# Turning inputs, z and outputs as 64-row tiles in one block, and giving each attention tile two PSUM banks by parity

**Profiler page.** The page is one execution under the profiler, slowest core; times in us unless marked ns, Lnnn a source line. Parts: engine busy times, 40 slices in busy tenths (PEclk is TensorE's granted clock), DMA queues, the critical chain, the costliest instruction groups (busy, mean ns, idle before and its releaser), DMA issues. The chain is left out here.

```text
span 421.6 us, 14510 instructions
## 1 busy us (share of the span) xinstructions
PE 396.5 (94%) x5363; PEld 269.9 (64%) x5363; DVE 336.6 (80%) x717; ACT 302.8 (72%) x658; POOL 289.7 (69%) x284
## 2 busy tenths in 40 slices
PE   4979998999999999999999999999999999999994
PEld 2656665556766767676666566666767767665563
DVE  4777887899799999899654377898999899864666
ACT  3767877778688878878864247688788878875424
POOL 2586888998888788877715346677777777761425
PEclk9998999999999999999999999999999999999999
DMA  7840000000000000000000000000000000000012
GB/s 192 306 111 3 2 5 2 3 2 2 11 12 9 15 9 8 12 13 9 8 9 14 0 2 2 9 9 8 15 9 8 15 10 8 14 6 14 7 37 64
DMA packets 21059, 10.45 MB, mean 25 GB/s; under 512 B 13252, under 2 KB 20224, under 8 KB 20992
## 3 DMA queue, kind: packets, MB, share of 16 engines
q1 hardware_dynamic: 20384, 9.32, 8.1%
q10 hardware_dynamic: 608, 0.21, 0.2%
HBM read 6.38 MB, written 1.05 MB: 18 GB/s over the span
## 5 line engine op out<-in xcount | busy, mean ns | idle before, releaser
L679 PE MATMUL psum<-wqkv_sb,h_t 128*128 128x512 f32 x192 | 93.4, 597 | 0.1
L476 POOL TENSOR_TENSOR qr<-rot 128x1024 f32<-128x1024 f32 x32 | 75.8, 2370 | 21.0 <-DVE rot L2131 16.7
L485 POOL TENSOR_TENSOR qr<-qr,inv 128x1024 f32<-128x1024 f32 x32 | 60.9, 1903 | 28.0 <-ACT inv L1481 28.0
L2139 DVE TENSOR_REDUCE ss<-sq 128x16 f32<-128x1024 f32 x32 | 38.9, 1216 | 14.1 <-ACT sq L1470 14.1
L2159 DVE TENSOR_REDUCE neg_max<-psum 128x4 f32<-128x512 f32 x64 | 41.2, 685 | 5.0 <-PE psum L679 4.0
L679 PE MATMUL psum<-z_t,w_sb 128*128 128x512 f32 (+1 forms) x96 | 44.7, 595 | 0.0
L1497 ACT ACTIVATE probs<-probs 128x512 f32<-128x512 f32 x62 | 38.0, 631 | 7.3 <-DVE probs L2166 6.4
L679 PEld LDWEIGHTS psum<-wqkv_sb,h_t 128*128 128x128 f32 x192 | 31.6, 191 | 17.4 <-issue 17.0
L2131 DVE TENSOR_TENSOR rot<-psum,cos_t 128x1024 f32<-128x1024 f32 x32 | 39.1, 1222 | 2.9 <-PE psum L679 1.9
L1441 ACT ACTIVATE gelu<-psum,columns 128x512 f32<-128x512 f32 (+1 forms) x24 | 16.5, 686 | 34.4 <-PE psum L679 34.4
L2166 DVE TENSOR_TENSOR probs<-psum,neg_max 128x512 f32<-128x512 f32 x62 | 39.7, 680 | 0.2
(11 more groups left out here) (157 smaller groups left out, 929.0 us busy)
## 6 DMA issues: line engine op xcount, KB each, us to landing
wqkv_sb<-in_L_ffn_wqkv SPq DMA_DIRECT2D x1, 1536.0 KB, 10.0
hcat<-middle SPq DMA_DIRECT2D x32, 32.0 KB
hcat<-middle SPq DMA_DIRECT2D x32, 31.8 KB
out_x<-pong SPq DMA_DIRECT2D x7, 128.0 KB, 1.8
x_in<-in_L_attn_x SPq DMA_DIRECT2D x2, 384.0 KB, 4.6
w_sb<-in_L_ffn_w SPq DMA_DIRECT2D x1, 682.0 KB
cos_base<-rotary_cos SPq DMA_DIRECT2D x1, 512.0 KB, 5.2
sin_base<-rotary_sin SPq DMA_DIRECT2D x1, 512.0 KB, 7.0
```

Source lines behind the costliest of these rows:

```text
L476: pool.tensor_tensor(o, a, b[:, :, ::-1, :], ALU.add).then_inc(s["add_ready"], 1)
L485: pool.tensor_tensor(a, a, inv[:, :].unsqueeze(2).to_broadcast([P, 2 * AH, DH]), ALU.mult).then_inc(s["qr_ready"], 1)
L679: return pe.matmul(o, w, m, start=start, stop=stop, skip_group_check=skip)
L2139: dve.tensor_reduce(ss[:, 0:4 * AH:2], sq[:, :].rearrange("p (h e) -> p h e", e=DH), AX.X, ALU.add).then_inc(s["ss_ready"], 1)
```

**Starting point.**

- median of 3 runs: 421.1 us (421.07 to 421.37)
- span of the profiled execution: 421.6 us
- TensorE matmul (PE) busy: 396.5 us (94%)
- VectorE (DVE) busy: 336.6 us (80%)
- ScalarE (ACT) busy: 302.8 us (72%)
- GpSimd (POOL) busy: 289.7 us (69%)
- PE waits for ACT's copy of the turned exponentials (`probs_t`): 3.4 us, 6 times
- steps from 172 to 204 us: PE, DVE, ACT, POOL busy of 32 us: 31.88, 29.50, 26.46, 25.26 us

**Reference program.**

```python
def local_attention(q, k, v):            # 8 heads of 64, window 64
    sim = einsum('bhwid,bhwjd->bhwij', bq, look_around(bk))
    sim = where(mask, -max, sim)
    return einsum('bhwij,bhwjd->bhwid', softmax(sim), look_around(bv))

def _layer(x, ...):
    h = shift_token(x)
    q, k, v = split(h @ wqkv, 3)
    q, k = rotary_xpos(l2norm(q) * qs, l2norm(k) * ksc)
    x = x + local_attention(q, k, v) @ wo
    z = layernorm(shift_token(x)) * lg + lb
    a, g = split(z @ w1 + b1, 2)
    return x + (a * gelu(g)) @ w2 + b2
```

**Change tried.** The banks are dealt out anew: `p_vo` moves to bank 1, `p_qk` to banks 2 and 3, and tile n has banks 4 and 5 or 6 and 7 by its parity for its turned queries, its scores, its turned exponentials and its weighed values. In the steps, inputs, z and outputs are turned as two halves of 64 rows, one half into bank 0 and one into bank 1, except for some tiles at the ends of the layers, which keep the 128-row form. The turn of z moves from behind the values of the step to between inputs and outputs, one step later (k-4), and ScalarE's copy of it moves ahead of the exponentials. GpSimd normalises z ahead of `keep_values`. The waits follow the new banks; in the first tiles and the feed-forward part only bank numbers and their waits change.

```diff
-        p_mix, p_qk, p_vo, p_turn, p_sc = (psum[:, i * 512:j * 512] for i, j in ((0, 1), (1, 3), (3, 4), (4, 6), (6, 8)))
+        p_mix, p_vo, p_qk = (psum[:, i * 512:j * 512] for i, j in ((0, 1), (1, 2), (2, 4)))
+        p_tile = [psum[:, i * 512:(i + 2) * 512] for i in (4, 6)]
...
+        def out_bank(t):
+
+            return 3 if t < 5 else 1
+
+        def whole_in(l, n):
+
+            return n < (3 if l else 6)
+
+        def whole_o(l, n):
+
+            return n > NT - 4 or (l == 0 and n < 2)
+
+        def whole_z(n):
+
+            return n > NT - 8
...
-            return ((1, 2), (6, 7), (4, 5), (1, 2))[i] if i < 4 else ((6, 7), (4, 5))[i % 2]
+            return ((2, 3), (4, 5), (6, 7), (2, 3))[i] if i < 4 else ((4, 5), (6, 7))[i % 2]
...
GpSimd:
                     staged(mix_values, k, par, 0)
+                    staged(normalise_z, k, par, -3)
                     staged(keep_values, k, par, 0)
-                    staged(normalise_z, k, par, -3)
...
TensorE, transpose_in:
                     mix_bank_read()
+                    if not whole_in(l, n):
+                        out_bank_read()
                     issued["in"] += 1
-                    pe.transpose(p_mix[:, 0:P], tile_of(stream[l], n), ident).then_inc(s["xtr_done"], 1)
+                    if whole_in(l, n):
+                        pe.transpose(p_mix[:, 0:P], tile_of(stream[l], n), ident).then_inc(s["xtr_done"], 1)
+                        return
+                    in_both[0] = issued["in"]
+                    for w in range(2):
+                        r = slice(w * W, (w + 1) * W)
+                        ins = pe.transpose(bank[w][:, 0:W], tile_of(stream[l], n)[r, :], ident[r, r])
+                    ins.then_inc(s["xtr_done"], 1)
...
transpose_qk:
-                    wait(pe, s["on_ready"], issued["pv"])
-                    wait(pe, s["qkt_ready"], issued["qkt"])
+                    wait(pe, s["on_ready"], N - 1)
...
-                            ins = pe.transpose(p_turn[:, w * 512 + c * W:w * 512 + (c + 1) * W], qr[r, at:at + P], ident[r, r])
+                            ins = pe.transpose(p_tile[par][:, w * 512 + c * W:w * 512 + (c + 1) * W], qr[r, at:at + P], ident[r, r])
...
scores:
-                    wait(pe, s["pt_ready"], N)
...
weigh_values:
-                    wait(pe, s["qkt_ready"], issued["qkt"])
-                    wait(pe, s["on_ready"], issued["pv"])
...
transpose_o:
+                    wait(pe, s["mid_ready"], issued["wo"])
+                    o_both[0] = issued["o"]
                     for c in range(PAIRS):
-                        ins = pe.transpose(p_vo[:, c * P:(c + 1) * P], o_n[:, c * P:(c + 1) * P], ident)
+                        for w in range(2):
+                            r = slice(w * W, (w + 1) * W)
+                            ins = pe.transpose(bank[w][:, P + c * W:P + (c + 1) * W], o_n[r, c * P:(c + 1) * P], ident[r, r])
                     ins.then_inc(s["ot_done"], 1)
...
transpose_z:
+                    for w in range(2):
+                        r = slice(w * W, (w + 1) * W)
+                        ins = pe.transpose(bank[w][:, 3 * P:3 * P + W], zn[r, par * P:(par + 1) * P], ident[r, r])
+                    ins.then_inc(s["zt_done"], 1)
...
attn_step:
                     staged(transpose_in, k, par, 3)
+                    staged(transpose_z, k, par, -4)
                     staged(transpose_o, k, par, -1)
                     staged(project_qk, k, par, 2)
                     staged(transpose_qk, k, par, 1)
                     staged(transpose_probs, k, par, 0)
                     staged(project_o, k, par, -1)
                     staged(project_v, k, par, 1)
-                    staged(transpose_z, k, par, -3)
                     staged(weigh_values, k, par, 0)
...
ScalarE, copy_o_t and attn_step:
+                    act.activation(o_t[:, :].rearrange("p (c i x) -> p i c x", i=2, x=W),
+                                   both(0, P, 3 * P).rearrange("p i (c x) -> p i c x", x=W), ACT.Copy
+                                   ).then_inc(s["ot_ready"], 1)
...
                         staged(copy_h_t, k, par, 3)
+                    staged(copy_z_t, k, par, -4)
                     staged(exponentials, k, par, 0, 0)
...
                     staged(rstd_of_z, k, par, -2)
-                    staged(copy_z_t, k, par, -3)
```

More of the change, by code:

```diff
@@ L251, in block_banks @@
         def block_banks(i):
-            return ((1, 2), (6, 7), (4, 5), (1, 2))[i] if i < 4 else ((6, 7), (4, 5))[i % 2]
+            return ((2, 3), (4, 5), (6, 7), (2, 3))[i] if i < 4 else ((4, 5), (6, 7))[i % 2]
         def product_bank(g, half):
-            return 7 if (g, half) == (NG - 1, 1) else 3
+            return 7 if (g, half) == (NG - 1, 1) else 1
         def added_bank(m, g, half):
-            return 1 + half if (m, g) == (DEPTH - 1, NG - 1) else product_bank(g, half)
+            return 2 + half if (m, g) == (DEPTH - 1, NG - 1) else product_bank(g, half)
         def capped(count, most):
@@ L682, in _, with mix_bank_read @@
             b_xg, b_qk, b_vg = bank[0][:, 0:PW], bank[1], bank[2:4]
-            issued = dict.fromkeys(("x", "gate", "y", "gqk", "vg", "state", "go", "og", "in", "qk", "v", "qkt", "sc", "pt",
-                                    "pv", "o", "wo", "z"), 0)
-            def mix_bank_read():
+            issued = dict.fromkeys(("x", "gate", "y", "gqk", "vg", "state", "go", "og", "in", "v",
+                                    "o", "wo", "z"), 0)
+            in_both, z_both, o_both = [0], [0], [0]
+            def mix_bank_read(beside=()):
                 for product, readers in (("x", ("xnt_ready",)), ("gate", ("kabs_ready", "gmin_ready")), ("y", ("yn_ready",)),
                                          ("in", ("ht_ready",)), ("wo", ("mid_ready",)), ("z", ("z_ready",))):
-                    for reader in readers:
+                    for reader in readers if product not in beside else ():
                         wait(pe, s[reader], issued[product])
+                if "o" not in beside:
+                    wait(pe, s["ot_ready"], o_both[0])
             def combine_gate_weights():
@@ L841, in transpose_o @@
                 wait(pe, s["og2_ready"], t + 1)
+                if out_bank(t) == 1:
+                    wait(pe, s["qg_ready"], NP)
+                    wait(pe, s["kd_ready"], NP)
                 wait(pe, s["v_ready"], issued["vg"])
@@ L848, in transpose_o @@
                 for i in range(2 * B):
-                    ins = pe.transpose(bank[3][:, i * P:(i + 1) * P],
+                    ins = pe.transpose(bank[out_bank(t)][:, i * P:(i + 1) * P],
                                        og2[:, par * VW + i * P:par * VW + (i + 1) * P], ident)
@@ L939, in free_bank, with out_bank_read @@
                         pe.wait_ge(s[ffn], a_layer * l - left)
+                def out_bank_read():
+                    wait(pe, s["vcur_ready"], issued["v"])
+                    wait(pe, s["ot_ready"], issued["o"])
+                    if l == 0:
+                        wait(pe, s["ogt_ready"], issued["og"])
                 def transpose_in(n, par):
@@ L967, in project_qk @@
                         pe.wait_ge(s["gin_ready"], NP)
+                        pe.wait_ge(s["ogt_ready"], 5)
                     free_bank(n, "hid_ready",
@@ L978, in project_v @@
                     wait(pe, s["ot_ready"], issued["o"])
+                    wait(pe, s["ht_ready"], in_both[0])
+                    wait(pe, s["z_ready"], z_both[0])
                     if N < 6:
@@ L981, in project_v @@
                     if N == 0:
-                        pe.wait_ge(s["gin_ready"], NP)
-                        pe.wait_ge(s["v_ready"], NP)
+                        pe.wait_ge(s["qg_ready"], NP)
+                        pe.wait_ge(s["kd_ready"], NP)
                     issued["v"] += 1
@@ L990, in transpose_qk @@
                     wait(pe, s["qr_ready"], N + 1)
-                    wait(pe, s["on_ready"], issued["pv"])
-                    wait(pe, s["qkt_ready"], issued["qkt"])
-                    if N < 3:
+                    wait(pe, s["on_ready"], N - 1)
+                    if n == 1 and l:
+                        pe.wait_ge(s["ffn_ready"], 2 * NG * l)
+                    if N == 1:
+                        pe.wait_ge(s["og1_ready"], NP)
+                        pe.wait_ge(s["osq_ready"], NP)
+                    if N == 0:
                         wait(pe, s["atm_ready"], NP)
@@ L1021, in scores @@
                             mask = masks_bf[r, m * P:(m + 1) * P].unsqueeze(1).to_broadcast([W, PAIRS, P])
[L1022 removed]
+                            mm(p_tile[par][w * W:(w + 1) * W, a * 512:(a + 1) * 512].rearrange("p (c k) -> p c k", c=PAIRS),
                                ident_bf[r, r], mask, start=True, stop=False, skip=True)
@@ L1034, in scores @@
                                     k = blocks[r, own:own + 2]
```

(75 more changed lines are left out.)

6 lines of the change are left out of this document (removed).

**Effect.** Change in run time: +0.95%.

The changed kernel takes 425.47 us (median of 4 runs, 424.27 to 426.53) against 421.18 us for the kernel before; the ratio is 1.0095 with a 95% interval of 1.0077 to 1.0113. It is slower, where faster had been forecast. Some executions of either kernel take about 2 us more than the rest. By their times two of the changed kernel's four runs are of this kind too (426.4 and 426.5 us, against 424.3 and 424.6). So like against like the change costs about 3 us: 424.4 against 421.2 us, and 424.5 against 421.6 us by the spans.

The account below looks back on a forecast made before the run. The prediction took attention steps as bound by busy TensorE and a nearly as tight second ring through VectorE and ScalarE, which would keep most of TensorE's gain. Sum: 421.1 - 3 (25 steps) - 1 (scores' waits) = 417 us, range 413.0 to 420.4.

Parts of the forecast that it names:

- TensorE would gain 0.3 to 0.45 us a step: Attention steps: shorter turns of outputs (0.21 us), input and z (0.1 to 0.25 us) free TensorE, 7 to 10 us in all.
- the spacing inside a long run of sixteen 64-row turns: Output turns on TensorE: sixteen 64-row turns take 0.55 us, so eight need about 0.28 us against 0.49 us before.
- a ring of VectorE and ScalarE: Attention steps: second ring, nearly as tight, keeps its order; TensorE holds it 0.2 us at most; 0.12 us counted, 3 us.
- the ends of the layers would gain 1 us: Mostly at the drains: scores no longer wait for the previous tile's copied turned scores; 3.4 us of waits, 1 us counted.
- the z copy ahead of the exponentials: ScalarE, attention steps: 0.44 us copy delays exponentials by 0.2 us a step beyond earlier output turns' gain; 424 us; slower 0.09.

**Why the prediction was wrong.**

**The main cause.** The kernel became slower, 424.4 us against 421.2, since the change made a block of very short turns behind the scores and put up to 12 wait instructions of TensorE into it (6 ahead of the input, 4 ahead of z, 2 ahead of the outputs), nearly all on counts that an earlier wait had already covered. With the waits that repeat an earlier one left out in this block alone the changed kernel took 420.1 us, so they cost it 4.3 us, more than the whole loss; left out everywhere it took 419.4 us. (424.4 us is from the runs without the stretch of lower clock, which the profiles of those two don't have either; the median of all is 425.5.) A wait instruction costs TensorE's sequencer 63 ns, measured in one run with 16 more of them ahead of z, which moved it by 1.00 us. Twelve would be 0.76 us by that, an estimate; the step lost 0.30 us to them (8.37 against 8.07), so more than half is hidden: the input still starts 0.97 to 0.98 us after the first product of the scores, as without them, and the delay shows behind it. How it divides among the 12 stays open. A second loss, 1.25 us in one step, comes from the bank that the halves of the input share with the values.

**That TensorE would gain 0.3 to 0.45 us a step.** This is the step that failed: it lost 0.23. The prediction priced the turns by the spacing inside a long run of sixteen 64-row turns (34 ns each), where no wait stands, took that for all of them, and put the waits ahead of each group at nothing. (For 25 steps its gain is 7.5 to 11 us, not 7 to 10.) The matmuls themselves do go that way: the outputs fell from 0.49 to 0.39 us. But input plus z rose to 0.58 us, the projection behind the block from 1.81 to 1.92 us, and in total TensorE's step went from 8.14 to 8.37 us. The 0.11 us at the projection are the switch from 64 to 128 rows: with all turns whole it is 1.81 again. Before, the rows changed between scores and input; there the tiles still change, from 64x64 to 64x128, and the weight loads are idle for 0.17 us as they were, so by these rows of the trace the switch was added and not moved. The Trainium skill, page "TensorEngine Tiling (Array Packing)", section "Tiling Modes", has it that changing the tiling mode drains the engine; the trace agrees in that the projection takes 0.11 us longer behind 64-row turns, but doesn't show the drain itself. The eight turns of the outputs with that switch behind them came at 49 ns each, not 34.

**That a ring of VectorE and ScalarE would keep most of the gain.** The direction was right, the size not: the prediction counted on 0.12 us a step, or 3 us. With the redundant waits left out of both kernels the step is 8.10 us before and mostly 8.06 to 8.08 after, the change gives 23 steps 0.5 us together, and the kernels take 419.7 and 419.4 us. That it is this ring which holds the step there is read from the timeline, and no run tests it: TensorE waits 0.19 us for VectorE's normalised outputs, ScalarE then waits for their turn, and the exponentials begin under the end of the z copy, so that copy is one of the links. Whether the step would be shorter without it was not tried.

**That the ends of the layers would gain 1 us.** They gained about half: 0.25 us between the layers and 0.29 us in the tail. The 1 us came from 3.4 us of TensorE's waits for the copy of the turned exponentials, taken for waits of the scores. Only two of the six were the scores' (0.29 us each), and those are gone; the other four, 2.8 us, are of the values' weighing, which waits for the copy of its own tile, and the changed kernel still has four with 2.8 us.

**That the z copy ahead of the exponentials was the way to be slower, with 424 us.** The direction and the time came near (424.4 us), the reason only in part, so that this was mostly luck; its own figure, 0.2 us in 25 steps less the 1 us of the ends, would be 425 us. The exponentials do start 1.16 us behind the start of the subtraction instead of 0.72. But the z copy runs late since the outputs' copy ahead of it is late, and that since TensorE reaches the outputs 0.36 us after they are ready instead of 0.06. With the waits out of the block and the z copy still at its new place the step is 8.07 us. With inputs, z and outputs all turned as 128 rows the step is 8.19 us; TensorE there waits longer for the exponentials, which stand behind the z copy (0.88 us for their turn instead of 0.76), so the copy seems to show as 0.05 us.

**What was missed altogether.** The halves of the input are written to bank 1, which the values' projection uses. In the first step of the second layer the input of tile 3 comes right behind the values of tile 0 and waits 0.89 us for their copy: 9.27 us instead of 8.02, 0.3% of the kernel by itself. With inputs turned as 128 rows that step took 8.02 us; with the redundant waits left out but the halves kept it still took 9.16 us.

**The sum.** By the profiles +1.70 - 0.25 + 1.25 + 0.65 - 0.29 = +3.1 us, which less the 0.16 us by which the changed kernel is ahead before the first of these steps is the 2.9 us between the spans. The waits' part of it can't be told as a plain difference, since leaving them out also gains 1.5 us in the kernel before.

**What to carry to other kernels.**

Price short instructions with what stands ahead of them: count the wait instructions of the engine's program between two groups, and put their time against the length of what is queued in front. A semaphore that an earlier wait of the same engine already covers need not be waited for again; leaving such waits out gave 0.4% even to the kernel before, where fewer of them stood among short instructions. And when a product is spread over a second bank, look for the one place where that bank's other user stands right ahead; here it was the first step of a layer.

**What the runs showed of the hardware.**

- A wait instruction of TensorE with two satisfied waits takes 63 ns of its sequencer's time (1.00 us for 16 of them, one run), and it is not named in the profile but as "issue" (0.84 us for the 16), or not at all where the modelled end of a matmul covers it.
- Behind 64-row turns a 128-row projection of four instructions took 1.91 to 1.92 us, behind 128-row turns 1.81 us.
- Two kernels with the same program up to there reached the first scores of the attention layer 1.5 us apart (88.34 and 89.83 us), the later one with a granted clock of 0.50 (1.2 GHz) from 31 to 33 us and back at 1.00 from 34, which is 0.66 on the mean from 30 to 35 us, the earlier one with 1.00 (2.4 GHz) throughout. TensorE was busy for all 5.00 us of the stretch in both, and for 3.53 and 3.54 of the 5 us ahead of it; what made the difference stays open. The first line is of the changed kernel, the second of the one with z back at its place (us, busy of PE, PEld, DVE, ACT and POOL, granted clock, DMA share, GB/s):

```profile
30.00:35.00 5.00, 5.00 (x54) 3.47 (x60) 2.55 (x8) 3.28 (x11) 2.75 (x4) 0.66 0.01 3
```

```profile
30.00:35.00 5.00, 5.00 (x105) 3.51 (x87) 3.91 (x8) 4.56 (x14) 3.99 (x5) 1.00 0.02 3
```
